# Four graph layers on one core: layer 2 sums the three parts of its features in one product of 198 columns, and adds its bias elsewhere

**Profile.** One profiled execution on the slowest core, in us unless ns is written; L12 is line 12 of the kernel. 1 busy time (PEld: TensorE's weight loads), 2 busy tenths in 40 slices (PEclk: granted clock), 3 DMA queues, 4 the chain that ended last, 5 costly groups with the idle time before them and its releaser, 6 DMA issues.

```text
span 2120.1 us, 50183 instructions
## 1 busy us (share of the span) xinstructions
PE 1674.0 (79%) x20517; PEld 1259.4 (59%) x20517; DVE 1585.6 (75%) x3976; ACT 1086.1 (51%) x2161; POOL 1476.2 (70%) x1366
## 2 busy tenths in 40 slices
PE   4879687877879587986888778896878878885786
PEld 2435556666567465675475565674666764764575
DVE  4897767868787768778778687777778787876564
ACT  3232547535655438535565357455484355543473
POOL 4787777777777777777777777777777777871000
PEclk7989889988899788997899888896999887995798
DMA  6346322333223332233223432233322332220000
GB/s 211 114 174 220 90 68 56 76 93 89 60 47 88 89 79 55 60 90 91 67 57 79 91 89 59 55 87 81 79 57 69 99 80 50 46 63 14 1 3 11
DMA packets 93177, 163.54 MB, mean 77 GB/s; under 512 B 25618, under 2 KB 59028, under 8 KB 90900
## 3 DMA queue, kind: packets, MB, share of 16 engines
q0 software_dynamic: 43264, 88.69, 18.3%
q1 hardware_dynamic: 49684, 71.65, 10.3%
HBM read 139.27 MB, written 20.97 MB: 76 GB/s over the span
## 4 chain that ended last, share of the span: by engine, by line
PE 30%; DVE 24%; POOL 21%; issue 12%; ACT 11%; DMA 1%; DVEq 0%; ACTq 0%; SPq 0%; POOLq 0%
POOL gathered L478 21%; PE ps_acc L1468 8%; ACT edges L1096 5%; PE ps_x L1410 3%; PE ps_acc L1396 3%; PE ps_s L1279 3%; PE ps_acc L1476 3%; DVE edges L710 3%; DVE edges L713 3%; DVE part L779 2%; PE ps_s L1306 2%; ACT cols L1161 2%; PE ps_acc L1481 1%; PE ps_acc L1399 1%; PE ps_x L1319 1%
## 5 line engine op out<-in xcount | busy, mean ns | idle before, releaser
L478 POOL DMA_INDIRECT gathered<-h_table,index x1352 | 1473.7, 1090 | 437.3 <-issue 410.8
L1468 PE MATMUL ps_acc<-part,edges 128*128 128x129 bf16 x6144 | 399.9, 226 | 105.9 <-DVE edges L713 105.2
L1468 PEld LDWEIGHTS ps_acc<-part,edges 128*128 128x128 bf16 x6144 | 377.9, 101 | 123.4 <-issue 93.0
L1476 PE MATMUL ps_acc<-part,edges 128*128 128x66 bf16 x6144 | 306.0, 198 | 55.2 <-DVE edges L722 43.8
L1161 ACT ACTIVATE cols<-ps_acc,t_neg 128x33 f32<-128x33 f32 (+1 forms) x384 | 130.9, 353 | 365.0 <-PE ps_acc L1468 257.1
L1476 PEld LDWEIGHTS ps_acc<-part,edges 128*128 128x128 bf16 x6144 | 273.7, 101 | 65.4 <-DVE aggT L645 29.8
L1096 ACT ACTIVATE edges<-ps_x,s_steep 128x1024 bf16<-128x1024 f32 x256 | 267.5, 1131 | 25.3 <-PE ps_x L1410 24.5
L1481 PE MATMUL ps_acc<-npart,mask 128*128 128x66 bf16 x3072 | 273.0, 200 | 0.0
L722 DVE TENSOR_TENSOR edges<-edges,mask 128x1024 bf16<-128x1024 bf16 x256 | 166.6, 691 | 34.6 <-ACT edges L1096 31.0
L1306 PE MATMUL ps_s<-edges,h_part 128*128 128x512 bf16 x672 | 165.8, 408 | 6.8 <-DVE aggT L642 6.8
L1481 PEld LDWEIGHTS ps_acc<-npart,mask 128*128 128x128 bf16 x3072 | 169.7, 101 | 0.0
(11 more groups left out here) (160 smaller groups left out, 2809.7 us busy)
## 6 DMA issues: line engine op xcount, KB each, us to landing
adj_in<-in_adj_dram SPq DMA_DIRECT2D x64, 512.0 KB
gathered<-h_table,index POOLq DMA_INDIRECT x1352
h_table<-edges SPq DMA_DIRECT2D x16, 1024.0 KB, 6.4
edges<-in_x_dram SPq DMA_DIRECT2D x8, 512.0 KB, 5.1
x_next<-h_table SPq DMA_DIRECT2D x32, 128.0 KB
h<-h_table SPq DMA_DIRECT2D x32, 128.0 KB
x_next<-in_x_dram SPq DMA_DIRECT2D x8, 512.0 KB
out_dram<-xc SPq DMA_DIRECT2D x16, 256.0 KB, 3.3
```

The lines of the kernel that those rows point to most:

```text
L478: nc.gpsimd.indirect_dma_start(out=gathered[:, t % SLOTS, k * C:(k + 1) * C], out_offset=None, in_=rows, in_offset=bass.IndirectOffsetOnAx ...
L1468: ins = nc.tensor.matmul(acc[:, side * D1:(side + 1) * D1], edges[:, 2 * side, j, t * P:(t + 1) * P], part[:, k, at:at + D1], start=(j == ...
L1476: nc.tensor.matmul(acc[:, g * 2 * D1:(g + 1) * 2 * D1], edges[:, g0 + g, j, t * P:(t + 1) * P], part[:, k, at:at + 2 * D1], start=(j == g ...
```

**Old kernel.**

| | before |
|---|---|
| median of 3 runs | 2129.74 us (2128.22 to 2131.5) |
| profiled execution | 2121.84 us, span 2120.1 us |
| TensorE clock granted, mean | 0.856 of full speed |
| TensorE busy (weight loads apart) | 1674.0 us, 79% |
| VectorE busy | 1585.6 us, 75% |
| ScalarE busy | 1086.1 us, 51% |
| GpSimd busy | 1476.2 us, 70% |
| chain that ended last | PE 30%, DVE 24%, POOL 21%, issue 12%, ACT 11% |

**Reference program.**

```python
x = x + L0(relu(layernorm(x)), adj)
x = x + L1(relu(layernorm(x)), adj)          # attention, 1 head, elu
x = x + L2(relu(layernorm(x)), adj)          # attention, 4 heads
x = x + L3(relu(layernorm(x)), adj)          # attention, 1 head

def L2(node_feats, adj_matrix):
    h = (node_feats @ W.T + b).reshape(B, N, H, C)          # H = 4, C = 32
    l_src = einsum('bihc,hc->bih', h, a_src)
    l_dst = einsum('bjhc,hc->bjh', h, a_dst)
    logits = leaky_relu(l_src[:, :, None, :] + l_dst[:, None, :, :], 0.2)
    logits = where(adj_matrix[..., None] == 1, logits, NEG_INF)
    probs = softmax(logits, axis=2)
    return einsum('bijh,bjhc->bihc', probs, h).reshape(B, N, H * C)
```

**Patch.** In layer 2 the three bf16 parts no longer add up in the same 66 columns of PSUM (one product for each part): a product takes the three parts side by side as 198 columns, for the edges of each head and for the mask of both heads. So a group and source tile has three products instead of nine, and three weight loads instead of nine. ScalarE scales 3 x 33 elements at a time into a wider view of `cols`, and VectorE adds the three parts and two sides with one reduction over six values instead of one addition. The bias of layer 2 joins only the 12 score columns of the features (the product had 140 columns) and is added to the residual `xc` by VectorE, once in a batch, at group 1.

```diff
--- before.py
+++ after.py
@@ -221,6 +221,7 @@
         numer = cols[:, 0:2 * (C + 1)].rearrange("p (k c) -> p k c", k=2)
         y = cols[:, 2 * (C + 1):4 * C + 2].rearrange("p (k c) -> p k c", k=2)
         y_exp = cols[:, 4 * C + 2:6 * C + 2].rearrange("p (k c) -> p k c", k=2)
+        wide = cols[:, 2 * (C + 1):2 * (C + 1) + 24 * (C // 2 + 2)].rearrange("p (i s k c) -> p i s k c", i=4, s=2, k=3)
         halves = cols[:, 8 * C:8 * C + 8 * (C + 1)].rearrange("p (k s c) -> p k s c", k=4, s=2)
 
 
@@ -810,6 +811,9 @@
                         continue
 
                     n = b * NA + A0[layer] + i
+                    if layer == 2 and i == 1:
+                        step(nc.vector.tensor_tensor(xc[:, :, :], xc[:, :, :],
+                                                     b2_all[:, 0:C].unsqueeze(1).to_broadcast([P, T, C]), ALU.add))
                     dve.wait_ge(acc_used, n + 1)
 
                     if more and layer == 3:
@@ -817,9 +821,13 @@
                     step.settle()
                     if layer == 3 and i == T // 2 + 1:
                         dve.wait_ge(x_done, 2 * b + 1)
-                    pair = halves[:, i % 4 - 1:i % 4 + 1, :, 0:HG * D1]
-                    nc.vector.tensor_tensor(numer[:, :, 0:HG * D1], pair[:, :, 0, :], pair[:, :, 1, :], ALU.add)\
-                      .then_inc(pairs_used, 1)
+                    if layer == 2:
+                        pair = wide[:, i % 4 - 1:i % 4 + 1].rearrange("p i s k c -> p i c (s k)")
+                        nc.vector.tensor_reduce(numer[:, :, 0:HG * D1], pair, AX.X, ALU.add).then_inc(pairs_used, 1)
+                    else:
+                        pair = halves[:, i % 4 - 1:i % 4 + 1, :, 0:HG * D1]
+                        nc.vector.tensor_tensor(numer[:, :, 0:HG * D1], pair[:, :, 0, :], pair[:, :, 1, :], ALU.add)\
+                          .then_inc(pairs_used, 1)
                     dve.wait_ge(pairs_used, b * (NA // 2) + (A0[layer] + i + 1) // 2)
                     nv = numer[:, :, 0:HG * D1].rearrange("p k (h d) -> p k h d", d=D1)
 
@@ -1155,9 +1163,14 @@
 
                     act.wait_ge(pairs_used, b * (NA // 2) + (A0[layer] + i) // 2 - 1)
                 acc = ps_acc[:, i % 2, 0:2 * HG * D1].rearrange("p (h s d) -> p h s d", h=HG, s=2)
+                acc_w = ps_acc[:, i % 2, 0:HG * 6 * (C // 4 + 1)].rearrange("p (h k s d) -> p h k s d", h=HG, k=3, s=2)
                 for g in range(HG):
                     at = t * H + g0 + g
                     for s, e in enumerate((e1, e2)):
+                        if layer == 2:
+                            ins = nc.scalar.activation(wide[:, i % 4, s, :, g * D1:(g + 1) * D1], acc_w[:, g, :, s, :],
+                                                       ACT.Copy, scale=e[:, at:at + 1])
+                            continue
                         ins = nc.scalar.activation(halves[:, i % 4, s, g * D1:(g + 1) * D1], acc[:, g, s, :],
                                                    ACT.Copy, scale=e[:, at:at + 1])
                 ins.then_inc(acc_used, 1)
@@ -1396,7 +1409,7 @@
                     ins = nc.tensor.matmul(ps_w[t % 2][:, 0:WW], hT[:, t * P:(t + 1) * P], wr[layer][:, :],
                                            start=True, stop=(layer != 2))
                     if layer == 2:
-                        ins = nc.tensor.matmul(ps_w[t % 2][:, 0:WW], one[0:1, 0:1].to_broadcast([1, P]), b2_all[0:1, :],
+                        ins = nc.tensor.matmul(ps_w[t % 2][:, C:WW], one[0:1, 0:1].to_broadcast([1, P]), b2_all[0:1, C:WW],
                                                start=False, stop=True)
                     ins.then_inc(wh_ps, 1)
 
@@ -1460,7 +1473,6 @@
 
                     t, g0 = i % T, i // T * HG
                     acc = ps_acc[:, i % 2, 0:2 * HG * D1]
-                    acc_v = acc.rearrange("p (h s d) -> p h s d", h=HG, s=2)
                     if layer != 2:
                         for k in range(3):
                             for side in range(2):
@@ -1470,17 +1482,16 @@
                                                        part[:, k, at:at + D1], start=(j == k == side == 0),
                                                        stop=(j == T - 1 and k == 2), skip_group_check=True)
                         return ins
+                    acc = ps_acc[:, i % 2, 0:HG * 6 * D1].rearrange("p (h k c) -> p h k c", h=HG, k=3)
                     for g in range(HG):
-                        for k in range(3):
-                            at = j * WJ + (g0 + g) * 2 * D1
-                            nc.tensor.matmul(acc[:, g * 2 * D1:(g + 1) * 2 * D1],
-                                             edges[:, g0 + g, j, t * P:(t + 1) * P], part[:, k, at:at + 2 * D1],
-                                             start=(j == g == k == 0), stop=False, skip_group_check=True)
-                    for k in range(3):
-                        at = j * (WJ // 2) + g0 * D1
-                        ins = nc.tensor.matmul(acc_v[:, :, 1, :], mask[:, j, t * P:(t + 1) * P],
-                                               npart[:, k, at:at + HG * D1].rearrange("p (h d) -> p h d", h=HG),
-                                               start=False, stop=(j == T - 1 and k == 2), skip_group_check=True)
+                        at = j * WJ + (g0 + g) * 2 * D1
+                        nc.tensor.matmul(acc[:, g], edges[:, g0 + g, j, t * P:(t + 1) * P], part[:, :, at:at + 2 * D1],
+                                         start=(j == g == 0), stop=False, skip_group_check=True)
+                    at = j * (WJ // 2) + g0 * D1
+                    ins = nc.tensor.matmul(acc[:, :, :, D1:2 * D1].rearrange("p h k d -> p k h d"),
+                                           mask[:, j, t * P:(t + 1) * P],
+                                           npart[:, :, at:at + HG * D1].rearrange("p k (h d) -> p k h d", h=HG),
+                                           start=False, stop=(j == T - 1), skip_group_check=True)
                     return ins
 
                 for i in range(GROUPS[layer] * T):
```

**Estimate beforehand.** Layer 2 was bound by a chain through TensorE, ScalarE and VectorE, with gathers close beside it. Terms -3 - 1 + 1.5 + 4.8 gave +2.3 us a batch, +14 over six, less 1 to 2 in the last: 2141 us, range 2123 to 2158.

**Outcome.** New time over old: 1.0155, so slower.

The changed kernel takes 2162.38 us (median of 4, 2161.37 to 2164.15), the kernel before 2129.28 us (median of 4); the ratio is 1.0155, with a 95% interval from 1.0137 to 1.0173. The change makes the kernel slower by 33 us. The forecast was 2141 us, between 2123 and 2158: right in direction, a third of the size.

What follows compares the result with a forecast made beforehand.

Steps and rivals of the forecast that it cites:

- the reduction on VectorE: End of layer 2: replaces the 0.29 us add, priced at 1.47 us; four pairs on the chain make 4.8 us a batch.
- The count of batches: Layer 2's +2.3 us counted only in the six batches that the gathers don't bound, +14 us.
- The last batch: Only one pair sits at the end of its layer 2, so it gives 1 to 2 us back.
- The features: Bias product of layer 2's tiles, 0.76 us on the chain, put at half: 8 tiles save about 3 us a batch.
- The balance of sums and copies: Layer 2 groups: three products instead of nine save 1 us a batch, ScalarE's wider copies add 1.5 us.
- The bias add: VectorE's add of about 1.2 us falls where VectorE waits; its port use may stretch a gather by up to 1 us.
- The strongest way to the other side: Reduction at one element a cycle hides behind TensorE, cheaper features win, gathers stop at 2122 us; faster by over 0.2%: 0.17.

**Why the prediction was right in its main cost and wrong in its size.**

**The main cause is the reduction on VectorE.** The prediction priced it by a similar reduction at 1.47 us, four times a batch on the chain. It measured 1594 ns against 294 ns of the add that it replaced, and the steps between the last four pairs of layer 2 grew by 1.3 us each, 5.2 us a batch for 4.8 forecast. With two values added in place of six (parts two and three of the features left out) the changed kernel took 2130.4 us instead of 2162.4 us; with one reduction of 1.49 us added to each pair of the unchanged kernel it took 2181.1 us instead of 2127.9 us. This step held in mechanism and in size. By the Trainium skill, VectorE: DVE Perf Modes, Rules for kernel authors, `tensor_reduce` on a hot path is the slowest VectorE operation. The trace agrees: the reduction takes 2.0 ns for each of its 792 values in, the add of 132 pairs 1.1 ns for each of its 264.

The forecast was 12 us more than before, as +2.3 us in each of six batches less 1 to 2 us in the last; 33 us were measured. In the two traces, which lie 41 us apart, the third to the seventh batch grew by 5.5 us in the mean. Three steps failed.

**The count of batches was too small.** The prediction let only six batches pay, as the gathers were to bound the first ones; in the trace of before they are indeed 73% of the chain in the first 450 us. But the first two batches grew too, by 9.0 and 2.8 us. The chain that ended last shows which of two nearly equal paths was later, not how much room lies beside it: before the change the first six batches lasted 240 to 247 us, and 176 gathers, the share of one batch, 243.6 to 245.6 us, so added time on the compute side came through in all eight batches, with 2.0 to 9.0 us. This missed step is worth about 12 us. The last batch, which was to give 1 to 2 us back, lost 2.0 us: its layer 2 grew by 2.8 us, of which the one reduction at its end is 1.3.

**The features gave back less.** The prediction took the bias product at 0.76 us in all eight tiles and halved it, 3 us a batch. In the seventh batch only the last four tiles ran at the half clock (granted clock 0.50 before, 0.54 after) and went from 0.76 to 0.53 us; the first four ran at the full clock (1.00) and went from 0.43 to 0.32 us. That is 1.4 us together, and the stage in front of layer 2's scores shrank by 1.3 us in the middle. The weight load that stays is the larger part of a narrow product: the two loads of a tile stand with 0.50 us beside the 0.53. The bias change alone took 2123.1 us against 2127.9 us, ratio 0.9989 with an interval up to 1.0001; the gathers then were 66% of the chain.

**The balance of sums and copies was mis-sized.** The prediction took 1 us a batch back for the sums and gave 1.5 us for ScalarE's copies, +0.5 us together. A source tile went as forecast from 0.28 us in nine products to 0.26 us in three. By the Trainium skill, TensorE: Matmul & The Clock Gate, "Wait — 56ns, not 53.3ns?", a product costs about 2.5 ns beside its columns at the full clock; the trace agrees, with 0.28 - 0.26 us over six products fewer, about 3 ns each. But only part of this gain lies on the chain: with the wide products and narrow copies, and two values added, layer 2 was 0.5 us a batch shorter than before, not 1. The four copies of a group take 0.23 us more, and ScalarE has six groups of them in a row without a gap, with TensorE waiting for the edges behind them. In the seventh batch that made 1.3 us. The stop of TensorE grew from 6.1 to 6.7 us, and the granted clock, 0.50 at its restart in both kernels, came back about one group later, which made 1.1 us more. Up to the first of the last four pairs, layer 2 changed by -0.3 to +2.4 us a batch in the changed kernel, +1.5 in the mean, where +0.5 was forecast. Narrow copies, with two values added, took 15 us less than wide ones (2115.8 against 2130.4 us), 1.5 us a batch of it in layer 2: the price of the copies was right, and the net term came out too small for the gain of the sums and for the clock. Why this part varies from batch to batch stays open.

**The bias add stayed off the chain,** as forecast: VectorE took 1218 ns for it, once a batch, and with the bias change alone no batch's layer 2 grew by more than 0.4 us.

**The strongest way to the other side did not come.** It had a faster reduction, at one element a cycle, hidden behind TensorE. At 2.0 ns a value it was no faster than the similar reduction (1.9 ns), and the four at the end of layer 2 stand on the chain one behind the other. But the gathers do stop the gain, if lower than at the 2122 us that it named: without the reduction they rise from 6% to 45% of the chain, and with narrow copies too to 62%, at 2115.8 us.

Together the reduction costs about 29 us net, as its removal shows, and the rest of the change 4 us; on this rest the copies cost 15 us, and the bias and the wide products give back some 12. The gathers took 1104 ns in the mean instead of 1090, but with the reduction added to the unchanged kernel the loss came with gathers of 1084 ns, and none of them on the chain: they are not its cause.

**What to carry to other kernels.**

Moving an accumulation out of PSUM into a reduction on another engine saved TensorE only the fixed cost of the products here (3 ns each), not their columns, and made the engines behind it read three times as many elements: price those copies and the reduction by rows of the same shape. Price a product at the granted clock of its own stretch: half of the bias products ran at the full clock. Where two paths are nearly level, as the gathers and the compute here, price an added cost in every batch and a saving only up to the other path. The position of an operation counts more than its share of busy time: of eight reductions a batch, four were on the chain, and they made most of the loss.

**What the runs showed of the hardware.**

- A reduction of strided fp32 values on VectorE takes 1037 ns for 512, 1474 ns for 768 and 1594 ns for 792 values: from 512 to 768 some 1.7 ns for each value in. The first two have 128 results and the last 132, with another stride; which of these makes the last 120 ns no run separates. An add of 1024 fp32 pairs takes 1218 ns.
- An fp32 product of 12 columns with a one-row weight takes 0.53 us for its two passes at a granted clock near half and 0.32 us at the full clock, where one of 140 columns takes 0.76 and 0.43 us: a twelfth of the columns, 25 to 30% less time.
- ScalarE's copies from PSUM follow each other at 0.17 us with 33 elements and at 0.23 us with 99.
